# DeepFM inference on one core: relus on VectorE, four gathers replaced by single-row fetches, and the order of the first loads

## The edit

Four quads instead of two are fetched row by row, now (4, 9), (4, 11), (4, 13) and (4, 15): 512 rows, 304 by SyncE and 208 by ScalarE, with the addresses loaded four at a time from a layout with one batch of four on each partition. ScalarE issues its rows between its other work. The relus move from ScalarE to VectorE. The weights' loads wait for the first slots. The pairs of the tails are gathered half a pair of blocks earlier. The tails' first layer gets two PSUM buffers, the second and third one each; the bias row is multiplied on one partition, and the first slice of the next block goes ahead of the second layer.

```diff
-BY_ROW = ((0, 14), (0, 15))
-ACT_ROWS = 32
-LOADED = 16
+BY_ROW = ((4, 9), (4, 11), (4, 13), (4, 15))
+LOADED = 4
+BATCHES = len(BY_ROW) * P // LOADED
+ACT_WEIGHTS = range(32, 36)
+ACT_EARLY = range(36, 48)
+ACT_IN_GROUP = (range(64, 71), range(75, 79))
+ACT_BETWEEN = range(71, 75)
+ACT_SINGLE = [range(79, 82)] + [range(96 + 3 * n, 99 + 3 * n) for n in range(6)]
+SP_BATCHES = (range(0, 32), range(48, 64), range(82, 96), range(114, 128))
...
+def tail_order():
+    order = [(TAIL_SLICE, TAILS[0] // 2)]
+    for b in TAILS:
+        if b % 2 == 1 and b != TAILS[-1]:
+            order.append((TAIL_SLICE, b // 2 + 1))
+        order += [(q, b) for q in range(QUADS) if (q, b) not in BY_ROW]
+    return order
...
-        tail_l0 = [ps1[:, half, 0, 0:P] for half in range(2)]
-        tail_l1 = [ps1[:, 2 + n, 0, 0:H2 // QUARTERS] for n in range(2)]
-        tail_l2 = [ps2[:, n, 0, 0:H3 // QUARTERS] for n in range(2)]
+        tail_l0 = [[ps1[:, 2 * n + half, 0, 0:P] for half in range(2)] for n in range(2)]
+        tail_l1 = ps2[:, 0, 0, 0:H2 // QUARTERS]
+        tail_l2 = ps2[:, 1, 0, 0:H3 // QUARTERS]
...
-            for first in range(singles[0], singles[-1] + 1, LOADED):
+            for batch in batches:
                 _, at = nc.values_load_multi_w_load_instructions(
-                    first_byte[0:1, first:first + LOADED], engines=[engine], min_val=0,
-                    max_val=(rows - 1) * ROW_BYTES,
+                    first_byte[batch:batch + 1, :], engines=[engine], min_val=0, max_val=(rows - 1) * ROW_BYTES,
...
             for n in range(len(TAILS)):
                 for part_ in range(2):
+                    dve.wait_ge(tail_l0_done, 2 * n + part_ + 1)
+                    nc.vector.tensor_scalar(r1[:, n, part_ * P:(part_ + 1) * P], tail_l0[n % 2][part_], 0.0, None,
+                                            ALU.max).then_inc(r1_ready, 1)
...
+                dve.wait_ge(tail_l1_done, n + 1)
+                nc.vector.tensor_scalar(r2[:, n, :], tail_l1, 0.0, None, ALU.max).then_inc(r2_ready, 1)
...
+                tail_l1_bias(n)
+                if more:
+                    tail_l0_slices(n + 1, [0])
                 tail_l1_all(n)
                 if more:
-                    tail_l0_slices(n + 1, [0, 1, 2])
+                    tail_l0_slices(n + 1, [1, 2])
...
+            act.wait_ge(slot_loaded[0], 16)
             act.dma_start(x_t[PAIR:TAIL, TAIL_SLICE, :], dense_t).then_inc(dense_loaded, 16)
...
+            fetch_rows(act, mybir.EngineType.Activation, ACT_WEIGHTS)
...
+            fetch_rows(act, mybir.EngineType.Activation, ACT_EARLY)
             act.wait_ge(col_loaded, 16)
-            for g in range(len(GROUPS)):
-                activate_group(g)
+            finish_group(0)
+            fetch_rows(act, mybir.EngineType.Activation, ACT_BETWEEN)
+            finish_group(1)
...
                 nc.scalar.activation(quad_squares[:, b], quad_rows[:, :, b, 0:D], ACT.Square,
                                      accum_out=quad_sq[:, b:b + 1]).then_inc(tail_squares, 1)
+                if n < len(ACT_SINGLE):
+                    fetch_rows(act, mybir.EngineType.Activation, ACT_SINGLE[n])
```

More of the change, by code:

```diff
@@ L63, in deepfm @@
     GATHERS = slots.shape[2]
-    SINGLES = single_slots.shape[2]
     ROW_BYTES = 4 * ROW
     FIRST = pair_column(1, GROUPS[1][0] // 2)
+    GROUPED = pair_column(0, 0) + sum(len(g) // 2 * (2 * QUADS + 1) for g in GROUPS)
     M1, M2, M3 = H1 // P, H2 // P, H3 // P
@@ L90, in deepfm @@
         row_id = sb("row_id", [P, GATHERS], I32)
[L91 to L95, removed]
+        single_slot = sb("single_slot", [BATCHES, 3, LOADED], I32)
+        single_wrap = sb("single_wrap", [BATCHES, LOADED])
+        single_wrapped = sb("single_wrapped", [BATCHES, LOADED])
+        single_low = sb("single_low", [BATCHES, LOADED])
+        first_byte = sb("first_byte", [BATCHES, LOADED], I32)
         quad_rows = sb("quad_rows", [P, QUADS, BLOCKS, ROW])
@@ L116, in deepfm @@
         emb_sum = sb("emb_sum", [P, BATCH])
-        bias_row = sb("bias_row", [P, H2 + H3])
-        first_one = sb("first_one", [P, BLOCK])
+        bias_row = sb("bias_row", [1, H2 + H3])
+        one_row = sb("one_row", [1, BLOCK])
         out_weight = sb("out_weight", [P, H3 // QUARTERS])
@@ L209, in deepfm, with fetch_rows @@
         table_bytes = table.rearrange("a b -> (a b)").bitcast(U8)
-        def fetch_rows(queue, engine, singles):
+        def fetch_rows(queue, engine, batches):
             queue.wait_ge(first_bytes_ready, 1)
-            for first in range(singles[0], singles[-1] + 1, LOADED):
+            for batch in batches:
                 _, at = nc.values_load_multi_w_load_instructions(
-                    first_byte[0:1, first:first + LOADED], engines=[engine], min_val=0,
-                    max_val=(rows - 1) * ROW_BYTES,
+                    first_byte[batch:batch + 1, :], engines=[engine], min_val=0, max_val=(rows - 1) * ROW_BYTES,
                     skip_runtime_bounds_check_because="VectorE has clamped these rows into the table")
-                for single, byte in enumerate(at, first):
+                for single, byte in enumerate(at, batch * LOADED):
                     unit, p = divmod(single, P)
@@ L226, in _ @@
         def _(sp):
-            for n, some in enumerate((slice(0, FIRST), slice(FIRST, GATHERS))):
-                sp.dma_start(slot[:, :, some], slots[:, :, some]).then_inc(slot_loaded[n], 16)
+            sp.dma_start(slot[:, :, 0:FIRST], slots[:, :, 0:FIRST]).then_inc(slot_loaded[0], 16)
             sp.dma_start(single_slot[:], single_slots).then_inc(single_slot_loaded, 16)
-            fetch_rows(sp, mybir.EngineType.SP, range(ACT_ROWS, SINGLES))
+            sp.dma_start(slot[:, :, FIRST:GATHERS], slots[:, :, FIRST:GATHERS]).then_inc(slot_loaded[1], 16)
+            for batches in SP_BATCHES:
+                fetch_rows(sp, mybir.EngineType.SP, batches)
             whole = out.rearrange("(a b) -> a b", a=1)
@@ L256, in _ @@
                         gather(gathered[g][q], quad_rows[:, q, b, :], quad_column(g, q, b))
[L257 to L263, removed]
+            for at, (k, b) in enumerate(tail_order(), GROUPED):
+                if k == TAIL_SLICE:
+                    gather(tail_pairs[b - TAILS[0] // 2], pair_rows[:, b, :], at)
+                else:
+                    gather(tail_gathered[b - TAILS[0]][k], quad_rows[:, k, b, :], at)
         @block.vector
@@ L329, in _ @@
             row_ids(0, slice(0, FIRST))
-            row_ids(1, slice(FIRST, GATHERS))
             raw, row0, byte0 = (single_slot[:, n, :] for n in range(3))
@@ L340, in _, with relu_group_h1, relu_group_h2, relu_group_h3 @@
                                            ).then_inc(first_bytes_ready, 1)
-            nc.vector.memset(bias_row[:], 0.0).then_inc(zeroed, 1)
-            nc.vector.memset(first_one[:], 0.0).then_inc(zeroed, 1)
+            row_ids(1, slice(FIRST, GATHERS))
             nc.vector.memset(s_sq[:, TAILS[0] * BLOCK:], 0.0).then_inc(zeroed, 1)
-            dve.wait_ge(zeroed, 3)
-            nc.vector.memset(first_one[0:1, :], 1.0).then_inc(one_set, 1)
+            nc.vector.memset(one_row[:], 1.0).then_inc(one_set, 1)
             dve.wait_ge(col_loaded, 16)
-            for g in range(len(GROUPS)):
-                for k in ORDER:
-                    turn_slice(g, k)
-                sum_group(g)
+            def relu_group_h1(g):
+                for m in range(M1 // 2):
+                    dve.wait_ge(l0_done, g * (M1 // 2) + m + 1)
+                    nc.vector.tensor_scalar(h1[:, 2 * m:2 * m + 2, cols(g)], ps1[:, m, :, 0:len(GROUPS[g]) * BLOCK],
+                                            0.0, None, ALU.max).then_inc(h1_ready, 1)
+            def relu_group_h2(g):
+                for m in range(M2):
+                    dve.wait_ge(l1_done, g * M2 + m // 2 * 2 + 2)
+                    nc.vector.tensor_scalar(h2[:, m, cols(g)], ps2[:, m // 2, m % 2, 0:len(GROUPS[g]) * BLOCK],
+                                            col[:, B1 + m:B1 + m + 1], 0.0, ALU.add, ALU.max).then_inc(h2_ready, 1)
+            def relu_group_h3(g):
+                dve.wait_ge(l2_done, g + 1)
+                for m in range(M3):
+                    nc.vector.tensor_scalar(h3[:, m, cols(g)], ps3[:, m, 0:len(GROUPS[g]) * BLOCK],
+                                            col[:, B2 + m:B2 + m + 1], 0.0, ALU.add, ALU.max).then_inc(h3_ready, 1)
             def turn_tail(n, quads):
@@ L391, in turn_pair @@
                                         ).then_inc(tail_x_ready[n + h], 1)
-            turn_pair(0)
-            turn_tail(0, range(QUADS))
+            for g in range(len(GROUPS)):
+                last = g == len(GROUPS) - 1
+                for k in ORDER:
+                    turn_slice(g, k)
+                relu_group_h1(g)
+                sum_group(g)
+                if last:
+                    turn_pair(0)
+                    turn_tail(0, [0, 1, 2, 3])
```

(58 more changed lines are left out.)

## What the kernel has to compute

```python
emb = emb_tables[f_idx, x_sparse]          # 512 x 26 x 32
lin = lin_tables[f_idx, x_sparse]          # 512 x 26
s = emb.sum(axis=1)
fm_logit = 0.5 * ((s * s).sum(axis=-1) - (emb * emb).sum(axis=(1, 2)))
h = jnp.concatenate([emb.reshape(emb.shape[0], F * D), x_dense], axis=1)
h = relu(h @ W0 + b0); h = relu(h @ W1 + b1); h = relu(h @ W2 + b2)
return sigmoid(lin.sum(axis=1) + fm_logit + (h @ Wout + bout)[:, 0])
```

## Where the time went without the edit

| | before |
|---|---|
| median of 3 runs (lowest to highest) | 143.81 us (143.04 to 144.7) |
| the profiled execution's own time | 143.55 us |
| its span, first to last instruction | 141.7 us |
| mean granted TensorE clock, share of full | 0.964 |
| busy PE / PEld / DVE / ACT / POOL | 108.3 / 100.2 / 37.8 / 26.4 / 96.9 us |
| chain that ended last | POOL 66%, issue 22%, DMA 5%, PE 3% |

### Its profile

One profiled execution on the slowest core, in us unless ns is written; L12 is line 12 of the kernel. 1 busy time (PEld: TensorE's weight loads), 2 busy tenths in 40 slices (PEclk: granted clock), 3 DMA queues, 4 the chain that ended last, 5 costly groups with the idle time before them and its releaser, 6 DMA issues.

```text
span 141.7 us, 5559 instructions
## 1 busy us (share of the span) xinstructions
PE 108.3 (76%) x2260; PEld 100.2 (71%) x2260; DVE 37.8 (27%) x192; ACT 26.4 (19%) x114; POOL 96.9 (68%) x106
## 2 busy tenths in 40 slices
PE   0003796384399999982879998999999889998982
PEld 0003786284399998981879988989898787877871
DVE  0551000000041400000054203353426243625331
ACT  0000400000009132000044332131323131312221
POOL 0577777777777777787777777777787777777300
PEclk9999999969959999999699999999999999999999
DMA  3999993222111101111101111111111111121100
GB/s 75 281 353 395 360 347 52 17 12 14 15 19 14 18 13 19 15 15 15 14 12 19 17 15 19 17 20 19 19 19 19 17 16 19 19 24 14 14 5 0
DMA packets 7209, 8.45 MB, mean 60 GB/s; under 512 B 3024, under 2 KB 5297, under 8 KB 7183
## 3 DMA queue, kind: packets, MB, share of 16 engines
q10 hardware_dynamic: 2921, 6.23, 13.1%
q0 software_dynamic: 3264, 1.73, 10.8%
q1 hardware_dynamic: 998, 0.14, 1.3%
HBM read 8.09 MB, written 0.00 MB: 57 GB/s over the span
## 4 chain that ended last, share of the span: by engine, by line
POOL 66%; issue 22%; DMA 5%; PE 3%; DVE 1%; POOLq 1%; ACT 1%; DVEq 0%
POOL quad_rows L244 61%; POOL pair_rows L244 5%; DMA quad_rows<-table,row_id 3%; DMA slot<-slots 2%; PE ps L524 1%; POOLq L76 1%; PE ps L510 1%; PE ps L536 0%; DVE h_t L400 0%; DVE h_t L411 0%; ACT r L644 0%; ACT r L636 0%; ACT probs L649 0%; PE ps_row L558 0%; DVE r L416 0%
## 5 line engine op out<-in xcount | busy, mean ns | idle before, releaser
L244 POOL DMA_INDIRECT quad_rows<-table,row_id x94 | 89.0, 947 | 28.7 <-issue 28.7
L424 PE MATMUL ps<-x_t,w_sb 128*128 128x128 f32 (+1 forms) x224 | 37.2, 338 | 26.5 <-DVE x_t L295 13.5
L424 PEld LDWEIGHTS ps<-x_t,w_sb 128*128 128x128 f32 (+1 forms) x224 | 34.9, 247 | 28.6 <-issue 23.4
L510 PE MATMUL ps<-w_sb,x_t 128*32 128x128 f32 (+1 forms) x896 | 30.1, 274 | 1.8 <-DVE x_t L358 1.8
L510 PEld LDWEIGHTS ps<-w_sb,x_t 128*32 128x32 f32 (+1 forms) x896 | 23.8, 110 | 3.5 <-DVE x_t L358 3.1
L424 PE MATMUL ps<-h,w_sb 128*128 128x128 f32 x160 | 18.5, 275 | 0.0
L424 PEld LDWEIGHTS ps<-h,w_sb 128*128 128x128 f32 x160 | 18.2, 192 | 0.0
L524 PE MATMUL ps<-w_sb,h_t 128*32 128x128 f32 x512 | 15.6, 274 | 2.5 <-DVE h_t L400 2.5
L524 PEld LDWEIGHTS ps<-w_sb,h_t 128*32 128x32 f32 x512 | 13.5, 110 | 4.7 <-DVE h_t L400 4.7
L295 DVE STREAM_TRANSPOSE x_t<-quad_rows 128x128 f32<-128x128 f32 x12 | 3.7, 312 | 48.7 <-DMA quad_rows<-table,row_id 48.6
L244 POOL DMA_INDIRECT pair_rows<-table,row_id x8 | 7.7, 964 | 6.7 <-DVE row_id L283 4.5
(11 more groups left out here) (71 smaller groups left out, 67.9 us busy)
## 6 DMA issues: line engine op xcount, KB each, us to landing
w_sb<-w ACTq DMA_DIRECT2D x7, 512.0 KB, 9.1
quad_rows<-table SPq DMA_DIRECT2D x224, 0.1 KB
w_sb<-w ACTq DMA_DIRECT2D x2, 1024.0 KB, 13.0
quad_rows<-table,row_id POOLq DMA_INDIRECT x94, 2.8
quad_rows<-table ACTq DMA_DIRECT2D x32, 0.1 KB
w_sb<-w ACTq DMA_DIRECT2D x1, 312.0 KB
pair_rows<-table,row_id POOLq DMA_INDIRECT x8, 3.7
slot<-slots SPq DMA_DIRECT2D x1, 78.0 KB, 4.3
```

The costliest lines, as they stand in the source:

```text
L244: pool.indirect_dma_start(out=dst, out_offset=None, in_=table, in_offset=bass.IndirectOffsetOnAxis(ap=row_id[:, at:at + 1], axis=0),).then ...
L424: return nc.tensor.matmul(ps_, w[0:rhs.shape[0], k, m * P:m * P + P], rhs, start=start, stop=stop, skip_group_check=True)
L510: mm = nc.tensor.matmul(in_quarter(tail_l0[half], j), x_t[0:rows_, k, tail_cols[n]], quarter(w0_sb[0:rows_, k, :], j)[:, some], start=(i = ...
```

## On the chip

New time over old: 1.158, so slower.

The changed kernel took 166.75 us (median, 164.84 to 167.99) beside 143.67 us for the kernel before: ratio 1.158, 95% interval 1.152 to 1.165. The profiled execution took 166.41 us with a span of 164.3 us, 22.6 us more than before.

A forecast was written before the change was run, and what follows sets the result against it. GpSimd's chain of gathers was taken to set the end; 143.81 us less 3.3 us for the shorter chain, earlier slots and relus, plus 0.7 us for ScalarE's late rows, gave about 141.2 us, range 138.5 to 149 us.

The forecast's parts named there:

- the pause between batches: SyncE's single rows: 1.37 us for loading 16 registers might shrink with 4, so 304 rows end at 126 us.
- The rival: SyncE's pause is a fixed cost of a load: near 215 us, half fixed about 170 us; slower by over 1% 0.30.
- ScalarE's rows: 12 rows in each late block, near 5 us; the last may land with or after the last gather: about 0.7 us back.
- a shorter chain of gathers: GpSimd's gathers, taken to set the end; with earlier slots and relus on VectorE, together about 3.3 us gained.
- TensorE's backlog: TensorE enters the late blocks behind; eight periods of 6.5 us leave little room to use more than 3 us.
- The first gather: Start of GpSimd's chain: as the weights wait, the first slots land sooner than after 3.21 us, by an estimated 0.7 us.
- two gathers less: GpSimd's chain: two more gathers taken off, 2 x 1.25 = 2.5 us.
- The relus on VectorE: Last block: they drop an engine change, some tenths of a us gained.

## Looking back

### Why the prediction was wrong: the price of one register load

The forecast was 141.2 us, faster; the kernel took 166.75 us.

**Main cause.** Cutting the loads of addresses from 16 registers to 4 made a single row cost SyncE 0.49 us, so that 304 rows last until 153.65 us, 26 us beyond the start of the last gather at 127.98 us. With only the loads set back to 16, on SyncE 153.17 us and on both queues 144.53 us were measured; with the single rows and their loads as before and all else of the change kept, 142.98 us (the kernel before 142.87 us beside these runs). Of the ratio of 1.158, the loads account for 0.149: SyncE's for 0.088, and ScalarE's, which show only once SyncE's are quick, for 0.061.

**The step that failed** is the pause between batches. The prediction read a pause of 1.37 us for 16 registers, from the end of one batch's last issue to the start of the next one's first, and let it shrink in proportion, to 1.37 / 4 = 0.34 us for 4. Taken the same way it was 0.70 us (median), of which the load itself was 0.57; the four rows took 1.23 us, as the 4 x 0.31 = 1.24 that were counted. A batch was 1.97 us on average where 1.58 was counted, and 76 batches make 0.39 x 76 = 30 us; the first row went 1.2 us sooner than counted, so SyncE's end moved from the 126 us of the forecast to 154 us. The pause was twice its forecast, a row a quarter dearer, and the margin against the last gather was a few us.

**The rival was named, and priced too far from the range.** The prediction gave 215 us for a pause wholly fixed and 170 us for one half fixed, with 0.30 for slower; the range ended at 149 us. (By the sum that gives 215, one half fixed gives about 175: 76 batches of 2.10 us are 159 us, with 6 us ahead and about 10 behind.) Pauses of 1.37 and 0.70 us mean that about a third of the longer one, 0.48 us, did not shrink, and that already sufficed. The loads by themselves, 0.57 us for 4 and 1.23 for 16, give about 0.35 us fixed and 0.055 us for each register; the line does not go on below 4, since a load of one took 0.50 us. The Trainium skill, "DMA: Bandwidth & Descriptors", section "Latency and other measured facts", states a floor of about 600 ns for `tensor_load`. Here a load of one took 0.50 us and one of 4 took 0.57 us, both a little under that floor, and longer ones come on top.

**ScalarE's rows** were counted as 0.7 us. They cost more. In the changed kernel TensorE waited for s_sq, ScalarE's squares of the summed embeddings, which stood behind rows that ScalarE fetches: 10.6 us behind 28 rows in the first group, and 3.6 us in six late blocks with 12 rows each. With SyncE's loads already of 16, these waits were 11.8 us; loads of 16 on ScalarE too brought them to 1.5 us and gave 8.6 us.

**The gain did not come either.** The forecast had 3.3 us from a shorter chain of gathers, and said that TensorE's backlog left little room for more. With four quads by row and all loads of 16 the kernel took 144.53 us, none of it gained: TensorE ends the chain (PE 48%), since it reaches the late blocks at 87.77 us, where it came to them at 83.87 in the kernel before and at 84.18 with two quads by row. It waited 17.1 us instead of 12.6 (two quads by row) for gathered quads of the groups, and gathers landed after 3.4 us instead of 2.7 (medians). What makes them late is open.

**What held.** The first gather came about 1 us sooner; two gathers less and that start had the last gather begin at 127.98 us instead of 131.6. The relus on VectorE were no loss, at least together with the new order and the PSUM buffers (ratio 1.002 with only the single rows taken back).

**Late rows cost more than their lateness.** Against the kernel before, the last rows land 154.80 - 134.14 = 20.7 us later, but the span is 22.6 us longer. TensorE had idled 12.62 us, and the last block then ran partly at the lower of the two clock levels: its second layer took 2.92 us, that of block 14 took 1.93 us. The granted clock in the 40 slices of the span after shows it (digit 5 is half speed, 1.2 GHz):

```profile
PEclk9999997559999955589999999999999999975559
```

### What to carry to other kernels

When work is moved from one queue to another, compute the receiving queue's rate for the form the change gives it, and its finish against its deadline; a cost that is free while it ends in time (loads of 4 with 224 rows: ratio 0.995) becomes the whole kernel when it does not. A duration read at one size says nothing of its fixed part: when the sum rests on scaling it down, the range has to reach the case in which much of it is fixed. Load many registers at once (up to 16 were tried here), and keep an engine's own fetches out of places where another engine waits for its next result.

### What the runs showed of the hardware

- The load of registers from SBUF, medians, and for 8 and 12 the shortest loads of that size: 0.50 us for 1 address, 0.57 for 4, 0.78 for 8, 0.95 for 12, 1.23 for 16; the profile shows no issue on the queue meanwhile.
- A single-row DMA landed about 1.15 us after its issue began (the last row of the changed kernel 1.15 us, of the run with loads of 16 on SyncE alone 1.17 us), a gather of 128 rows 2.5 to 3.4 us (medians of the runs) after it.
- In the five kernels with three or four quads by row and SyncE's loads of 16, gathers of quads landed with a median of 3.3 to 3.4 us; with two quads, or with all loads of 4 or 1, 2.5 to 2.8 us. It goes with faster fetching of more single rows, but no run separates the cause.
